# Routed rows of h scattered to their slots ahead of the experts, transposed by DVE instead of TensorE

## The edit

h rows in DRAM get 32 more columns: the token number and the 16 combine weights. While the shared expert runs, GpSimd first writes empty rows to all slots of a new DRAM tensor (84 x 128 rows of 544 floats), then scatters the whole rows (2,176 bytes, four times each) to their slots, from a ring of 8 tiles in SBUF that SyncE loads. The small table of slots and the gathers per tile are gone. For each tile SyncE (ACT for the tiles beyond 64) loads the rows by four DMAs as quarters, 32 partitions each, and one DVE instruction transposes them in blocks of 32 x 32 into an SBUF buffer; TensorE transposes no rows of h any more. The rows of the gate and up weights are reordered on the host to match. A tile's token numbers and weights come by a DMA of 17 columns, and ACT takes the weight of the tile's expert. Scatters to the output now wait only for those of the experts before (numbers EVEN_AT and ODD_AT, worked out while routing), so those of one expert may overlap. The diff, without blank lines and some declarations:

```diff
@@ -57,7 +57,13 @@
 SENT = 4
 NEWTON = 3
 GUESS = float(0x5F3759DF)
-SLOT_COLS = SLOT_TILES + 2
+SLOT_COLS = SLOT_TILES + 4
+TOKEN_AT = H
+ROW_W = H + 32
+ROWS = 8
+INIT_TILES = 12
@@ -66,11 +72,13 @@
 COUNTS_AT = 21
 WALK_AT = 34
 UNIT0_AT = 35
+CHOSEN_AT = 22
+ROWS_AT = 30
 def build(nc, x, ctx_t, w_ij, bias, gate_t, sh, gu, dn, out):
-    h_dram = nc.dram_tensor("h_rows", [TOKENS + P, H], F32, kind="Internal").ap()
-    slots_dram = nc.dram_tensor("slot_rows", [SLOT_COLS * P, 2], I32, kind="Internal").ap()
+    h_dram = nc.dram_tensor("h_rows", [TOKENS, ROW_W], F32, kind="Internal").ap()
+    sorted_dram = nc.dram_tensor("sorted_rows", [SLOT_COLS * P, ROW_W], F32, kind="Internal").ap()
     x_rows = x.rearrange("b s h -> (b s) h")
     with ExitStack() as ctx:
@@ -88,12 +96,10 @@
         rw_both = sb("rw_both", [P, KC, P], F32R)
         rw_hi = sb("rw_hi", [P, KC, P], F32R)
         lg_t = sb("lg_t", [P, BLOCK], F32)
-        slot_tab = sb("slot_tab", [P, SLOT_COLS, 2], I32)
-        gather_row = sb("gather_row", [P, 2], I32)
-        scatter_row = sb("scatter_row", [P, 2, 2], I32)
-        walk = sb("walk", [P, 5, SLOT_COLS], I32)
-        UNIT_AT, SPLIT_AT, LOAD_AT, NEXT_AT, MORE_AT = range(5)
+        scatter_row = sb("scatter_row", [P, 2, 1 + E], F32)
+        walk = sb("walk", [P, 8, SLOT_COLS], I32)
+        UNIT_AT, SPLIT_AT, LOAD_AT, NEXT_AT, MORE_AT, EXPERT_AT, EVEN_AT, ODD_AT = range(8)
         logits = sb("logits", [P, TILES, LOGITS], F32)
@@ -155,13 +158,12 @@
         hn_ring = at("hn_ring", 0, [P, GROUP, H], F32)
         tanh_ring = at("tanh_ring", 8192, [P, GROUP, H], F32)
         sj = at("sj", 16384, [P, BLOCKS - 1, S], F32)
-        h_ring = at("h_ring", 0, [P, 2, H], F32)
-        ht_hi = at("ht_hi", 4096, [P, 2, H], F32R)
-        ht_lo = at("ht_lo", 8192, [P, 2, H], F32R)
+        rows_ring = at("rows_ring", 0, [P, ROWS, ROW_W], F32)
+        ht_hi = at("ht_hi", 8192, [P, 2, H], F32R)
         y_ring = at("y_ring", 12288, [P, 2, H], F32)
-        act_buf = at("act_buf", 16384, [P, len(DOWN) * P], F32)
-        at_hi = at("at_hi", 17920, [P, len(DOWN) * P], F32R)
-        at_lo = at("at_lo", 19456, [P, len(DOWN) * P], F32R)
+        act_buf = at("act_buf", 17408, [P, len(DOWN) * P], F32)
+        at_hi = at("at_hi", 18944, [P, len(DOWN) * P], F32R)
+        at_lo = at("at_lo", 20480, [P, len(DOWN) * P], F32R)
         ctx_sb = at("ctx_sb", SMALL, [P, TOKENS], F32)
         acc_first = at("acc_first", SMALL + 8192, [P, (TILES - GROUP) * H], F32)
         weights = at("weights", SMALL, [P, 2 * BUF_W], F32R)
@@ -169,6 +171,10 @@
         ht_at = SMALL + FIRST + SECOND
         sht = at("sht", ht_at, [P, HT_SLOTS, 2, KC, BLOCK], F32R)
         stage = at("stage", ht_at + HT_BYTES // HT_SLOTS, [P, NCH, GU_W], F32)
+        quarters_at = ht_at + HT_BYTES // HT_SLOTS + 4 * NCH * GU_W
+        quarters = at("quarters", quarters_at, [P, 2, H], F32)
+        ht_rows = at("ht_rows", quarters_at + 4096, [P, 2, H], F32)
+        ht_lo = at("ht_lo", quarters_at + 8192, [P, 2, H], F32R)
         rest_at = ht_at + HT_BYTES
         sh_stage = at("sh_stage", rest_at, [P, RING, SH_W], F32)
         acc_last = at("acc_last", rest_at + 4 * RING * SH_W, [P, GROUP * H], F32)
@@ -255,8 +262,13 @@
         def walked(eng, row, n):
-            top = {NEXT_AT: E - 1, MORE_AT: MORE_TILES}.get(row, E)
+            top = {NEXT_AT: E - 1, MORE_AT: MORE_TILES, EXPERT_AT: E - 1}.get(row, E)
             return eng.snap(eng.value_load(walk[0:1, row, bass.ds(n, 1)], min_val=0, max_val=top))
+        def landings(eng, row, n):
+            return eng.snap(eng.value_load(walk[0:1, row, bass.ds(n, 1)], min_val=16, max_val=16 * (SLOT_COLS // 2 + 1)))
         def buffer_of(unit):
@@ -287,7 +299,17 @@
                           x_rows[g * rows:(g + 1) * rows, :].rearrange("(t p) h -> p t h", p=P)
                           ).then_inc(x_in[g], 16)
-        def expert_steps(eng, step):
+        def load_quarters(eng, n, b):
+            at_least(eng, eht_done, n - 1)
+            alone(eng)
+            rows = sorted_dram.rearrange("(n s r) c -> n s r c", s=KC, r=P // KC)[bass.ds(n, 1), :, :, :]
+            for i in range(KC):
+                eng.dma_start(quarters[i * P // KC:(i + 1) * P // KC, b, :].rearrange("r (s f) -> r s f", s=KC),
+                              rows[:, :, :, i * P:(i + 1) * P].rearrange("o s r f -> r (o s) f")
+                              ).then_inc(quarters_in[b], 16)
+        def expert_steps(eng, step, ahead=None):
             step(0, 0)
@@ -300,8 +322,10 @@
                     with eng.Fori(0, MORE_TILES // 4) as i:
                         n = half * (MORE_TILES // 2) + i * 2
                         with eng.If(more > n):
-                            step(n + SURE_TILES, 0)
-                            step(n + (SURE_TILES + 1), 1)
+                            for b in range(2):
+                                if ahead:
+                                    ahead(n + (SURE_TILES + b + 3), (b + 1) % 2)
+                                step(n + (SURE_TILES + b), b)
             return more + SURE_TILES
@@ -338,7 +362,13 @@
             def store_h(t):
                 sp.wait_ge(h_ready, t + 1)
-                sp.dma_start(h_dram[t * P:(t + 1) * P, :], hn_ring[:, t % GROUP, :]).then_inc(hn_out[t % GROUP], 16)
+                sp.dma_start(h_dram[t * P:(t + 1) * P, 0:H], hn_ring[:, t % GROUP, :]).then_inc(hn_out[t % GROUP], 16)
+            def load_rows(t):
+                if t >= ROWS:
+                    sp.wait_ge(rows_out[t % ROWS], TOPK * 16)
+                sp.dma_start(rows_ring[:, t % ROWS, :], h_dram[t * P:(t + 1) * P, :]).then_inc(rows_in[t % ROWS], 16)
             def store_out(t):
@@ -370,17 +400,41 @@
                 if s % SCH == 0 and s > 0:
                     for t in range(s // SCH * GROUP - GROUP, s // SCH * GROUP):
                         store_out(t)
+                if s == CHOSEN_AT:
+                    sp.wait_ge(weights_ready, 1)
+                    sp.wait_ge(consts, 2)
+                    dst = h_dram[:, TOKEN_AT:ROW_W].rearrange("(t p) c -> p t c", p=P)
+                    sp.dma_start(dst, payload[:, :, :]).then_inc(payload_out, 16)
+                if s == CHOSEN_AT + 1:
+                    sp.wait_ge(payload_out, 16)
+                    sp.wait_ge(ht_done, TILES)
+                    for q in hn_out:
+                        sp.wait_ge(q, BLOCKS * 16)
+                    for t in range(ROWS):
+                        load_rows(t)
+                if ROWS_AT <= s < ROWS_AT + TILES - ROWS:
+                    load_rows(ROWS + s - ROWS_AT)
                 if s == WALK_AT:
                     sp.wait_ge(walk_ready, 1)
                     sp.wait_ge(up_done, (BLOCKS - 1) * SCH)
                     load_unit(walked(sp, NEXT_AT, SLOT_TILES), 0)
             load_unit(walked(sp, NEXT_AT, SLOT_TILES + 1), 1)
+            for q in rows_out:
+                sp.wait_ge(q, TILES // ROWS * TOPK * 16)
+            for n in range(3):
+                load_quarters(sp, n, n % 2)
             for t in range(TILES - GROUP, TILES):
                 store_out(t)
-            with sp.Fori(0, SLOT_TILES) as n:
+            def next_unit(n):
                 with sp.If(walked(sp, LOAD_AT, n) > 0):
                     load_unit(walked(sp, NEXT_AT, n), walked(sp, UNIT_AT, n) + 2)
+            for b, n in steps_of(sp, 0, SURE_TILES):
+                load_quarters(sp, n + 3, (b + 1) % 2)
+                next_unit(n)
+            with sp.Fori(SURE_TILES, SLOT_TILES) as n:
+                next_unit(n)
         @block.scalar
@@ -549,7 +603,7 @@
             def ht_high(n, b):
                 act.wait_ge(eht_done, n + 1)
                 at_least(act, eup_done, n - 1)
-                nc.scalar.activation(ht_hi[:, b, :], ps_ht[b][:, :], ACT.Copy).then_inc(ehthi_done, 1)
+                nc.scalar.activation(ht_hi[:, b, :], ht_rows[:, b, :], ACT.Copy).then_inc(ehthi_done, 1)
             def at_high(n):
                 act.wait_ge(eat_done, n + 1)
@@ -563,11 +617,14 @@
             def scaled_y(n, b):
+                expert = walked(act, EXPERT_AT, n)
                 act.wait_ge(edown_done, n + 1)
-                act.wait_ge(scatter_row_ready, n + 1)
-                at_least(act, scattered, n * 16)
+                act.wait_ge(scatter_row_in[b], (n // 2 + 1) * 16)
+                if not isinstance(n, int) or n > 1:
+                    act.wait_ge(scattered[b], (n // 2 + 1) * 16)
+                    alone(act)
                 nc.scalar.activation(y_ring[:, b, :], ps_y[b][:, :], ACT.Copy,
-                                     scale=scatter_row[:, b, 1:2].bitcast(F32)).then_inc(y_ready, 1)
+                                     scale=scatter_row[:, b, bass.ds(expert + 1, 1)]).then_inc(y_ready, 1)
             def step(n, b, split=None):
@@ -610,7 +667,10 @@
                     step(n, b)
-            scaled_y(expert_steps(act, expert_step) - 1, 1)
```

(166 more changed lines are left out.)

## What the kernel has to compute

```python
x = x + (0.6 * sigmoid(si[:, :, None] + sj[:, None, :] + b) + 0.4 * layernorm(x))   # si, sj: ctx_512 @ W halves, layernorm(x) . Wj
h = layernorm(x).reshape(-1, 512)
routing_probs = softmax(h @ gate_w.T)                     # 16 experts
topk_w, topk_idx = top_k(routing_probs, 4)
topk_w = topk_w / topk_w.sum(-1, keepdims=True)
combine = (one_hot(topk_idx, 16) * topk_w[..., None]).sum(1)
shared = silu_mul(h @ shared_gate_up.T, 1408) @ shared_down.T * sigmoid(h @ shared_gate_vec.T)
for e in range(16):                                       # silu_mul(gu, n) = silu(gu[:, :n]) * gu[:, n:]
    sparse += silu_mul(h @ expert_gate_up[e].T, 352) @ expert_down[e].T * combine[:, e:e+1]
x = x + shared + sparse
```

## Where the time went without the edit

| | |
|---|---|
| time, median of 3 runs | 914.5 us (914.08 to 914.95) |
| the profiled execution | 912.35 us, span 910.6 us |
| PE busy | 881.0 us (97%) |
| DVE / ACT / POOL busy | 463.1 / 397.2 / 294.6 us |
| chain that ended last | PE 92%, DVE 4%, DMA 1%, ACT 1%, issue 1% |
| HBM read / written | 93.97 / 27.94 MB |
| granted TensorE clock, mean | 0.996 |

### One profiled run, no edit

One profiled execution on the slowest core, in us unless ns is written; L12 is line 12 of the kernel. 1 busy time (PEld: TensorE's weight loads), 2 busy tenths in 40 slices (PEclk: granted clock), 3 DMA queues, 4 the chain that ended last, 5 costly groups with the idle time before them and its releaser, 6 DMA issues.

```text
span 910.6 us, 19289 instructions
## 1 busy us (share of the span) xinstructions
PE 881.0 (97%) x4648; PEld 774.7 (85%) x4649; DVE 463.1 (51%) x955; ACT 397.2 (44%) x699; POOL 294.6 (32%) x374
## 2 busy tenths in 40 slices
PE   5999989999999999999999999999999999999994
PEld 3788868888888888888999999999999999999993
DVE  7877766447788654434533444435334444344221
ACT  4557464434333344424444454444444544445331
POOL 1000000000004776503444434444444444444442
PEclk9999999999999999999999999999999999999998
DMA  7732333422422273406756766667567666674442
GB/s 267 246 105 92 129 115 131 136 80 94 150 104 89 87 245 107 149 12 199 169 101 153 174 160 147 128 161 175 97 151 180 162 138 137 153 177 80 74 87 36
DMA packets 48356, 122.37 MB, mean 134 GB/s; under 512 B 8064, under 2 KB 8096, under 8 KB 48320
## 3 DMA queue, kind: packets, MB, share of 16 engines
q1 hardware_dynamic: 29440, 82.36, 26.8%
q0 software_dynamic: 18592, 39.04, 24.1%
q10 hardware_dynamic: 288, 0.52, 0.2%
HBM read 93.97 MB, written 27.94 MB: 134 GB/s over the span
## 4 chain that ended last, share of the span: by engine, by line
PE 92%; DVE 4%; DMA 1%; ACT 1%; issue 1%; POOL 0%; SPq 0%; ACTq 0%; POOLq 0%; DVEq 0%
PE ps_gu L1162 18%; PE ps_gu L1164 18%; PE ps_gu L1163 18%; PE ps_sy L1162 10%; PE ps_sy L1163 10%; PE ps_sy L1164 10%; PE ps_gu L1319 3%; PE ps_sy L1301 2%; PE ps_tr L1301 2%; DVE stats L630 1%; DMA acc_first<-in_x 1%; DVE wsh L723 1%; PE ps_tr L1173 1%; DMA out_rows<-y_ring,scatter_row 1%; ACT hn_ring L415 0%
## 5 line engine op out<-in xcount | busy, mean ns | idle before, releaser
L1162 PE MATMUL ps_gu<-weights,ht_hi 128*128 x576 | 198.1, 344 | 0.6 <-DVE act_buf L1105 0.6
L1163 PE MATMUL ps_gu<-weights,ht_hi 128*128 x576 | 186.3, 324 | 0.0
L1164 PE MATMUL ps_gu<-weights,ht_lo 128*128 x576 | 186.3, 323 | 0.0
L1430 POOL DMA_INDIRECT out_rows<-y_ring,scatter_row x72 | 114.3, 1588 | 210.6 <-ACT y_ring L569 147.0
L1099 DVE TENSOR_TENSOR at_lo<-ps_gu,at_hi 128x384 fp32r<-128x384 f32 x72 | 40.1, 557 | 265.1 <-ACT at_hi L557 265.1
L1396 POOL DMA_INDIRECT slot_rows<-payload,slot_i x64 | 69.9, 1092 | 275.5 <-DVE slot_i L902 252.2
L1162 PE MATMUL ps_gu<-sht,wsh 128*128 128x512 f32 (+1 forms) x360 | 139.8, 388 | 1.7 <-DVE sht L731 1.5
L1164 PE MATMUL ps_gu<-sht,wsh 128*128 128x512 f32 (+1 forms) x360 | 139.0, 386 | 0.0
L1163 PE MATMUL ps_gu<-sht,wsh 128*128 128x512 f32 (+1 forms) x360 | 138.9, 386 | 0.0
L569 ACT ACTIVATE y_ring<-ps_sy,scatter_row 128x512 f32<-128x512 f32 x72 | 49.5, 687 | 166.1 <-PE ps_sy L1164 107.7
L1162 PEld LDWEIGHTS ps_gu<-weights,ht_hi 128*128 128x128 f32 x576 | 108.7, 189 | 0.9 <-issue 0.9
(11 more groups left out here) (190 smaller groups left out, 1417.3 us busy)
## 6 DMA issues: line engine op xcount, KB each, us to landing
sh_stage<-in_sh SPq DMA_DIRECT2D x44, 768.0 KB, 4.4
stage<-in_gu SPq DMA_DIRECT2D x64, 352.0 KB, 4.6
stage<-in_dn SPq DMA_DIRECT2D x32, 256.0 KB, 4.5
h_rows<-hn_ring SPq DMA_DIRECT2D x16, 256.0 KB, 6.3
out_rows<-acc_first SPq DMA_DIRECT2D x12, 256.0 KB, 2.1
stage<-in_dn SPq DMA_DIRECT2D x16, 192.0 KB, 4.3
acc_first<-in_x SPq DMA_DIRECT2D x2, 1024.0 KB, 10.1
h_ring<-h_rows,gather_row POOLq DMA_INDIRECT x74, 3.6
```

The source lines that it names most:

```text
L1162: pe.matmul(dst, lhs_hi, rhs_hi, start=start, stop=False)
L1163: pe.matmul(dst, lhs_hi, rhs_lo, start=False, stop=False)
L1164: return pe.matmul(dst, lhs_lo, rhs_hi, start=False, stop=stop)
L1430: pool.indirect_dma_start(out, bass.IndirectOffsetOnAxis(ap=scatter_row[:, b, 0:1], axis=0), y_ring[:, b, :], None, bounds_check=TOKENS + ...
```

## A guess before measuring

The prediction took TensorE to set the time in the expert part, with tiles about 6.7 us apart. Its sum was 914.5 - 32 (transposes) - 4 (last scatter) + 5 (late quarters) = 883 us, range 872 to 905 us.

## On the chip

The edit cost 7.7% of the run time.

The changed kernel took 984.03 us (median, 982.62 to 986.77), the kernel before 914.29 us in runs beside it: the ratio is 1.0773, 95% interval 1.0754 to 1.0792. It is 70 us slower, where 883 us was predicted.

The account below looks back on a forecast made before the run.

Parts of the forecast that it names:

- removing the transposes from TensorE saves 0.44 us a tile, 32 us: Expert part: TensorE sets the time, and moving four transposes of h per tile to DVE saves 72 x 0.44 = 32 us.
- GpSimd's part per tile was never on the path and brings nothing: Expert tiles: GpSimd's shorter work per tile and the absent gather were never on the path and bring nothing.
- the quarters come 0 to 1 us late at each new unit: Expert part: quarters, loaded by SyncE in one order with the weights, arrive 0 to 1 us late at some 14 units, 5 us.
- the row scatters fit in while the shared expert runs: Routing: 64 whole-row scatters at the old pace finish 30 us before the expert part; half as slow again costs about 15 us.
- The rival in which they would take twice the time: Routing: row scatters at nearly twice the time hold experts up 30 us; with quarters 14 us late, 922 us; slower 0.10.
- the overlapping scatters save 4 us at the end: Kernel end: the last scatter no longer waits 4.7 us for the one before it, saving perhaps 4 us.
- both tiles belong to one expert: Kernel end: the last two scatters' tiles likely share an expert, the condition for saving perhaps 4 us.

## Looking back

### Why the prediction was wrong

**The cause.** The change made the kernel 70 us slower (984.0 us for 914.3) because it put two DMA loads between one expert tile and the next where there had been data in SBUF or loads far ahead. One is the small load of a tile's token numbers and weights, on GpSimd's queue behind the scatter of the tile before. The other is the load of the rows of h as quarters, which stands in SyncE's order behind a wait of the next expert's weights. With both moved out of the way, the kernel with all the rest of the change took 914.6 us, a ratio of 1.0006 (0.9992 to 1.0021) to the kernel before; with the small load alone moved it took 974.2, with the quarters alone 988.5. So neither has a share of its own to be added. Whichever is left costs 60 to 74 us, but in different ways: the small load makes nearly every tile longer (most take 7.0 to 8.0 us for 6.7, and up to 9.4 at a change of expert), the quarters only those at the change of expert, where 14 of the first 61 steps took 8.5 to 13.3 us. In the changed kernel itself the one that binds is the small load: between 440 and 890 us ACT, which scales a tile's result (y) by the weights, waits for it for 201 us, DVE for the quarters for 17 us.

**That removing the transposes from TensorE saves 0.44 us a tile, 32 us.** The size was right for an ordinary tile, and the conclusion wrong. With both loads moved, ordinary tiles came 6.25 to 6.35 us apart instead of 6.7 to 6.8. But tiles around a change of expert took 6.5 to 7.4 us, so the first 61 steps saved 10 us and not 27. In the changed kernel nothing of it is seen, since TensorE sets the pace no more: it has 40% of the chain of waits for 92% before.

**That GpSimd's part per tile was never on the path and brings nothing.** This is the step that failed. It counted what GpSimd was spared (gather and copies) and did not price the load that came in their place. y, GpSimd's issue of this tile's scatter, its issue of the next row load, the landing, ACT's queue, the next y: these make a closed loop of 0.7 + 2.2 + 4.1 + 0.2, 7.1 us in the trace, and TensorE's 6.3 us fit within it. The term stood at 0 us in the sum. Taken out with the quarters already early, it was worth 988.5 - 914.6 = 74 us; the loop of 7.1 us alone gives (7.1 - 6.3) x 71 = 57 us by an estimate, and what makes many steps longer than the loop (7.68 us on the mean) was not settled. That such a loop suffices by itself was shown in the kernel before: with only its 1 KB copy per tile made a DMA on that queue it took 948.2 us for 915.1.

**Why so small a load took 4.4 us.** It is issued right behind a 256 KB scatter on the same queue, whose landing takes 5.0 us. On ACT's queue, at the same moment and beside the same scatter, it landed in 2.1 us, and on GpSimd's queue the one load with no scatter ahead of it, the first, in 2.0 us. The Trainium skill ("DMA: Bandwidth & Descriptors", section "Queues, rings and completion order") says that each DMA engine goes round between the queues it has work for, one packet at a time; the landings agree with that. A faster landing did not make that kernel faster, though (997.7 us), because ACT then waited for GpSimd's signal ahead of the next split.

**That the quarters come 0 to 1 us late at each new unit (change of expert), 5 us in all.** The mechanism was right, the size was not: with the small load moved it was 974.2 - 914.6 = 60 us. At one change in that kernel the quarters landed 7.9 us after the end of the product, where the prediction's splits and landing make 6.9 (3 x 0.8 + 4.5). The splits took 1.8 us and the landing 3.2, less than assumed; missing from the count was the time in which SyncE issues the last chunk and the four quarters, 2.9 us after the last split. In all DVE stood for the quarters for 36 us in 13 waits.

The prediction also had nothing for TensorE's clock. After standing 2.8 us at such a change, TensorE ran for some 3.5 us at 1.2 GHz; between 440 and 890 us its mean granted clock was 0.96, with both loads moved 1.00, which is some 18 us by an estimate. In the changed kernel the longer steps of the other loop hide most of the quarters' wait: moving the quarters alone brought nothing.

**That the row scatters fit in while the shared expert runs.** Right: the last of 64 started at 374.9 us, where the last of the small ones had started at 374.8, and the first y came 3.2 us later. The rival in which they would take twice the time did not happen.

**That the overlapping scatters save 4 us at the end.** Not seen. 1.5 us came back between the last y and the end (11.3 to 9.8 us), 3.2 us with both loads moved (8.1 us), but neither by an overlap of the last two scatters. In the changed kernel they start 7.2 us apart, more than a landing takes (4.9 us); with both loads moved the last one still waits for the one before it (4.3 us of the chain, 4.7 in the kernel before). That both tiles belong to one expert was a guess, and the wait speaks against it.

**Why the repaired kernel ties and does not win.** Its ordinary tiles are faster by 0.4 to 0.5 us, and its first 61 steps by 10.2 us together, but its last ten are slower by 11.6 us: there a tile takes 7.96 us, because ACT issues the quarters between y and the split that the next down product waits for. At unit changes its steps are 6.6 and 7.4 us. All this is read from its trace; nothing of it was tried alone. Also open is why the kernel in which the small load was issued just one step ahead, with the quarters as they were, took 941.4 us, less than the 974.2 us of the one with it two tiles ahead. Its mean granted clock was 1.00 for 0.96, by the estimate above 18 of the 33 us, and its waits for quarters were 7 us instead of 36; but no run tells why the order of SyncE hurt it less.

### What to carry to other kernels

When a copy from SBUF becomes a DMA, do not ask whether its engine was on the path; draw the loop that its landing closes from one tile to the next, add up issue, landing and consumer, and compare that with the step of the engine that binds. Count the issuing engine's own time in every such path, and look at TensorE's granted clock wherever the change makes it stand. A load that depends on nothing recent belongs as many tiles ahead as there are buffers, on a queue with nothing large before it, and its issue belongs where that engine idles: the same load took the kernel to 1,029 us when ACT issued it right after y, and to 974 us when it did so in its idle time. When two such delays hide each other, removing one shows little (10 us or nothing here, 69 us for both), so try both together before calling either innocent.

### What the runs showed of the hardware

- A DMA of 8.5 KB in pieces of 68 bytes landed in 4.4 us behind a 256 KB accumulating scatter on GpSimd's queue, in 2.1 us on ACT's queue beside it, and in 2.0 us on GpSimd's queue with no scatter ahead (one load). While an expert's weights were moving, some took 5.4 to 6.1 us on ACT's queue too.
- An indirect scatter of 128 rows of 2,176 bytes cost GpSimd 1.13 us, hardly more than one of 8 bytes a row (1.09 us).
- DVE transposed 128 x 512 floats in blocks of 32 x 32 in 1.09 us, against 0.44 us of TensorE's time for the same rows.
- After standing 2.8 us, TensorE was granted 1.2 GHz for some 3.5 us: its matmuls of gate and up started 0.29 us apart, at 2.4 GHz 0.16 us.
- ACT spent 2 us in its queue, between y and the next instruction on data, on one DMA issue, register operations and branches; this is not counted as busy and is called "issue" in the waits.
